# The quantised feed-forward stage: straight-line tiles on five engines, SiLU and rounding offsets on ScalarE

**Profiler page.** One profiled execution on the slowest core, in us unless ns is written; L12 is line 12 of the kernel. 1 busy time (PEld: TensorE's weight loads), 2 busy tenths in 40 slices (PEclk: granted clock), 3 DMA queues, 4 the chain that ended last, 5 costly groups with the idle time before them and its releaser, 6 DMA issues. The chain is left out here.

```text
span 1638.9 us, 32066 instructions
## 1 busy us (share of the span) xinstructions
PE 1256.9 (77%) x10835; PEld 962.7 (59%) x10843; DVE 1268.1 (77%) x3559; ACT 868.7 (53%) x1803; POOL 592.3 (36%) x790
## 2 busy tenths in 40 slices
PE   0879999999998699998568687857999999524423
PEld 0857767777776477775346465635777777412213
DVE  6568888888885399997445554538999999659986
ACT  0744554455553355553235253547999999453423
POOL 3014444444443355553000010135667676200013
PEclk9989999999998799997558777978999999856755
DMA  3100000000000100000400000000000000000002
GB/s 107 30 1 1 1 0 0 0 0 0 0 0 1 44 21 24 20 18 13 145 1 2 2 2 1 3 13 7 14 14 17 14 14 16 14 0 0 0 26 77
DMA packets 30220, 27.23 MB, mean 17 GB/s; under 512 B 3836, under 2 KB 27295, under 8 KB 30114
## 3 DMA queue, kind: packets, MB, share of 16 engines
q1 hardware_dynamic: 27728, 23.70, 4.9%
q10 hardware_dynamic: 2386, 2.15, 0.4%
HBM read 21.65 MB, written 4.19 MB: 16 GB/s over the span
## 5 line engine op out<-in xcount | busy, mean ns | idle before, releaser
L1000 POOL TENSOR_TENSOR g_var_eps<-g_mv,g_eps 128x8 f32<-128x8 f32 x8 | 1.6, 203 | 283.1 <-DVE g_mv L1251 283.1
L407 ACT ACTIVATE a_y<-a_y,a_ym,a_yr 128x224 f32<-128x224 f32 x64 | 33.2, 565 | 87.1 <-POOL a_ym L335 87.1
L399 ACT ACTIVATE a_th<-a_cv 128x512 f32<-128x512 f32 x32 | 20.2, 630 | 98.0 <-DVE a_cv L593 98.0
L498 PEld LDWEIGHTS a_p<-a_xdt,a_mix 64*64 64x64 f32 x2048 | 62.4, 135 | 15.7 <-issue 15.7
L1501 PE MATMUL d_p<-d_hc,e_gate_up 128*128 128x256 f32 x256 | 70.2, 397 | 1.8 <-ACT d_hc L1452 0.8
L1517 PE MATMUL d_p<-e_down,d_mm 128*128 128x128 f32 x512 | 70.4, 280 | 1.3 <-DVE d_mm L1601 1.3
L451 PE MATMUL a_p<-a_mix,a_after 128*128 128x512 f32 x128 | 70.7, 635 | 0.7 <-ACT a_mix L377 0.7
L320 POOL TENSOR_TENSOR a_xdt<-a_xt,a_edt 128x448 f32<-128x448 f32 x32 | 30.8, 961 | 110.1 <-ACT a_xt L402 109.5
L1508 PE MATMUL d_p<-d_hc,e_gate_up 128*128 128x256 f32 x256 | 69.4, 394 | 0.1
L593 DVE SCALAR_TENSOR_TENSOR a_cv<-a_pad,a_convh,a_th 128x256 f32<-128x256 f32 x128 | 59.0, 482 | 10.3 <-ACT a_th L391 8.0
L498 PE MATMUL a_p<-a_xdt,a_mix 64*64 64x28 f32 x2048 | 65.7, 217 | 1.0 <-issue 0.4
(11 more groups left out here) (292 smaller groups left out, 4356.7 us busy)
## 6 DMA issues: line engine op xcount, KB each, us to landing
b_ctxT<-in_ctxT SPq DMA_DIRECT2D x32, 128.0 KB, 2.0
c_f<-in_f SPq DMA_DIRECT2D x4, 1024.0 KB, 12.7
d_ctxT<-in_ctxT SPq DMA_DIRECT2D x32, 128.0 KB, 2.0
out_x<-g_X SPq DMA_DIRECT2D x16, 256.0 KB, 2.3
a_w_in<-in_w_in SPq DMA_DIRECT2D x1, 516.0 KB
c_result<-in_wvT ACTq DMA_DIRECT2D x1, 512.0 KB, 5.1
c_result<-in_wout ACTq DMA_DIRECT2D x1, 512.0 KB, 7.2
e_gate_up<-in_gate_up SPq DMA_DIRECT2D x1, 512.0 KB, 5.7
```

The source lines that it names most:

```text
L407: ins = act.activation(y[:, h, j, :], y[:, h, j, :], ACT.Identity, scale=yr[:, h, j:j + 1], bias=ym[:, h, j:j + 1])
L498: ins = pe.matmul(flat(lo[:, :, :])[rows, at:at + HP], mix[rows, h, j, q, :], xdt[rows, h, j, HP * q:HP * q + HP], start=True, stop=True)
```

**Starting point.**

| what | value |
|---|---|
| measured, median of 3 | 1646.46 us (1639.92 to 1648.59) |
| profiled execution: its own time, its span | 1640.73 us, 1638.9 us |
| first rounding of the up loop waits for | the first maximum, whose 16 reductions run 1450.8 to 1460.0 us |
| up loop | about 1463 to 1566.6 us |
| down loop | 1568.0 to 1638.9 us |
| starts of two following VectorE roundings in the down loop | 1600.13 and 1607.66 us |
| 1480 to 1500 us: busy VectorE, TensorE, ScalarE, GpSimd | 19.78, 7.95, 8.31, 0.00 us; TensorE clock 0.75 |
| 1590 to 1610 us: the same | 16.46, 8.22, 5.87, 8.64 us; TensorE clock 0.50 |
| ScalarE in the stage, mean of one: tanh 128x512, conversion to bf16 128x512, conversion 128x1536 | 687, 597, 1475 ns |

**Task.**

```python
def _ste_round(v):
    return v + jax.lax.stop_gradient(jnp.round(v) - v)
def _act_fake_quant(x, clip_factor):
    scale = jax.nn.sigmoid(clip_factor) * jnp.max(jnp.abs(x)) / QMAX
    return jnp.clip(_ste_round(x / scale), -QMAX - 1.0, QMAX) * scale
...
xq = _act_fake_quant(x, clip_x[0])                       # x: layernorm of the residual stream
gate = jnp.einsum('bsh,ih->bsi', xq, _weight_fake_quant(w_gate))
up = jnp.einsum('bsh,ih->bsi', xq, _weight_fake_quant(w_up))
h = _act_fake_quant(jax.nn.silu(gate) * up, clip_down[0])
return jnp.einsum('bsi,hi->bsh', h, _weight_fake_quant(w_down))
```

**Patch.** Both loops become straight-line code: a helper lays the steps of all 16 tiles out in a fixed interleaving, each tile 200 slots behind the one before it. Rounding by the large constant moves from VectorE to ScalarE in both loops. Tanh and two VectorE products per chunk become SiLU on ScalarE and one product. `hid` is laid out tile by tile, so that a tile's 3 x 512 values are contiguous. Each chunk has its own pair of PSUM banks, and the transposes and down products share two more. In the down loop VectorE takes the offset off and applies the upper limit while it converts from f32 to bf16, then applies the lower limit in bf16; the ScalarE conversion goes. A fill of the last chunk's 32 unused partitions over all rows (6.88 us) goes as well.

```diff
...
-def weave(lag, at, step):
+def weave(lag, at, step, tiles=NTILE):
     last = max(at.values())
     due = set(at.values())
-    for now in range((NTILE - 1) * lag + last + 1):
-        for t in range(max(0, (now - last + lag - 1) // lag), min(NTILE, now // lag + 1)):
+    for now in range((tiles - 1) * lag + last + 1):
+        for t in range(max(0, (now - last + lag - 1) // lag), min(tiles, now // lag + 1)):
             if now - t * lag in due:
...
-    PAIRS = NTILE // 2
+    DEEP = 4
+    LAG = 200
+    AT = {"round": 0, "clip": 40, "qT": 66, "xq": 130, "g0": 164, "g1": 200, "s0": 212, "g2": 236, "s1": 246,
+          "h0": 250, "s2": 280, "h1": 284, "h2": 318, "peak": 360}
+    DOWN = {"round": 0, "high": 150, "low": 250, "down": 320, "scale": 500, "sum": 570}
...
-        hid = m.sb("hid", [P, NC_, NSUB * P])
+        hid = m.sb("hid", [P, NTILE, NC_, TILE])
...
-        gs, hs, both = m.sb("gs", [P, NC_]), m.sb("hs", [P, NC_]), m.sb("both", [P, NC_])
-        q32 = m.sb("q32", [P, 2, 2, TILE])
+        gs, us = m.sb("gs", [P, NC_]), m.sb("us", [P, NC_])
+        q32 = m.sb("q32", [P, 2, TILE])
         xq = m.sb("xq", [P, 2, TILE], BF16)
-        th = m.sb("th", [P, 2, 2, TILE])
+        silu = m.sb("silu", [P, NC_, TILE])
+        q16 = m.sb("q16", [P, 2, NC_ * TILE], BF16)
...
-        pb = [[m.ps(f"p{h}{k}", [P, SUBS, P]) for k in range(4)] for h in range(2)]
+        pt = [m.ps(f"t{k}", [P, SUBS, P]) for k in range(2)]
+        pg = [[m.ps(f"g{c}{k}", [P, SUBS, P]) for k in range(2)] for c in range(NC_)]
...
-        y2 = [norm[:, 12 * h:12 * h + 12, :].rearrange("p (c j) e -> p c (j e)", c=NC_) for h in range(2)]
+        y2 = [norm[:, 12 * k:12 * k + 12, :].rearrange("p j e -> p (j e)") for k in range(DEEP)]
+        scaled = norm[:, 12 * DEEP:12 * DEEP + 2 * SUBS, :].rearrange("p (k j) e -> p k j e", k=2)
...
+            def down(k, t, h):
+                if k == DOWN["sum"]:
+                    pool.wait_ge(s_ps, t + 1)
+                    xs = G.X[:, t * SUBS:t * SUBS + SUBS, :]
+                    pool.tensor_tensor(xs, xs, scaled[:, t % 2, :, :], ALU.add).then_inc(s_sum, 1)
+
+            everywhere(0)
+            everywhere(1)
+            weave(LAG, DOWN, down, NTILE)
...
-            with act.Fori(0, PAIRS) as i:
-                for h in range(2):
-                    t = 2 * i + h
-                    need(act, s_qT, t + 1)
-                    act.activation(xq[:, h, :], flat(pb[h][0][:, :, :]), ACT.Copy, bias=-MAGIC).then_inc(s_xq, 1)
+                act.activation(wT[:, k, :, :], pg[k][0][:, 0:NC_, :], ACT.Copy, bias=-MAGIC)
+            act.activation(wdT[:, 0:2, :], pg[2][0][:, 0:2, :], ACT.Copy, bias=-MAGIC)
+            act.activation(wdT[0:KC[2], 2, :], pg[2][0][0:KC[2], 2, :], ACT.Copy, bias=-MAGIC)
+            act.activation(row[:, :], pg[2][1][:, 0, :], ACT.Copy).then_inc(s_wc, 1)
+            act.wait_ge(s_row, 2)
+
+            def step(k, t, h):
+                if k == AT["round"]:
+                    need(act, s_clp, t - 1)
+                    act.activation(q32[:, t % 2, :], wide(norm[:, t * SUBS:t * SUBS + SUBS, :]), ACT.Identity,
+                                   scale=sinv[:, 0:1], bias=magic[:, :]).then_inc(s_round, 1)
+                if k == AT["xq"]:
+                    act.wait_ge(s_qT, t + 1)
+                    act.activation(xq[:, t % 2, :], flat(pt[t % 2][:, :, :]), ACT.Copy, bias=-MAGIC).then_inc(s_xq, 1)
                 for c in range(NC_):
-                    for h in range(2):
-                        n = 2 * NC_ * i + 2 * c + h + 1
-                        need(act, s_gu, n)
-                        k = KC[c]
-                        act.activation(th[0:k, h, c % 2, :], flat(pb[h][(1, 3, 1)[c]])[0:k, :], ACT.Tanh,
-                                       scale=hs[0:k, c:c + 1]).then_inc(s_th, 1)
-
-            def turn_down(i):
-                for h in range(2):
-                    need(act, s_hr, 4 * i + h + 3)
-                    act.activation(hq[:, h, :, :], y2[h], ACT.Copy, bias=-MAGIC).then_inc(s_hq, 1)
-
-            turn_down(0)
-            with act.Fori(1, PAIRS) as i:
-
-                need_apart(act, s_out, 2 * i, G.passed_act)
-                turn_down(i)
+                    if k == AT[f"s{c}"]:
+                        act.wait_ge(s_gu[c], t + 1)
+                        act.activation(silu[:, c, :], flat(pg[c][0][:, :, :]), ACT.Silu,
+                                       scale=gs[:, c:c + 1]).then_inc(s_silu[c], 1)
+
+            def down(k, t, h):
+                if k == DOWN["round"]:
+                    need(act, s_high, t - DEEP + 1)
+                    act.activation(y2[t % DEEP], wide(hid[:, t, :, :]), ACT.Identity, scale=sinv[:, 1:2],
+                                   bias=magic[:, :]).then_inc(s_hr, 1)
+
+            weave(LAG, AT, step, NTILE)
+            act.wait_ge(s_scale, 7)
+            weave(LAG, DOWN, down, NTILE)
...
-            with pe.Fori(0, PAIRS) as i:
-                for h in range(2):
-                    need(pe, s_round, 4 * i + h + 3)
-                    for j in range(SUBS):
-                        ins = pe.transpose(pb[h][0][:, j, :], q32[:, h, 1, P * j:P * j + P], G.ident[:, :])
+
+            def step(k, t, h):
+                if k == AT["qT"]:
+                    need(pe, s_xq, t - 1)
+                    pe.wait_ge(s_clp, t + 1)
+                    for j in range(SUBS):
+                        ins = pe.transpose(pt[t % 2][:, j, :], q32[:, t % 2, P * j:P * j + P], G.ident[:, :])
                     ins.then_inc(s_qT, 1)
                 for c in range(NC_):
-                    for h in range(2):
-                        if c == 0:
-                            need(pe, s_xq, 2 * i + h + 1)
-                        if c == 2:
-                            need(pe, s_hid, 2 * NC_ * i + h + 1)
-                        k = KC[c]
-                        for o, b in enumerate(((1, 2), (3, 0), (1, 2))[c]):
-                            ins = pe.matmul(flat(pb[h][b][:, :, :]), wT[:, o, c, :], xq[:, h, :], start=True, stop=True)
-                        ins.then_inc(s_gu, 1)
-
-            def down(i):
-                for h in range(2):
-                    need(pe, s_hq, 2 * i + h + 1)
+                    if k == AT[f"g{c}"]:
+                        pe.wait_ge(s_xq, t + 1)
+                        need(pe, s_hid[c], t)
+                        for o in range(2):
+                            ins = pe.matmul(flat(pg[c][o][:, :, :]), wT[:, o, c, :], xq[:, t % 2, :], start=True, stop=True)
+                        ins.then_inc(s_gu[c], 1)
+
+            def down(k, t, h):
+                if k == DOWN["down"]:
+                    need(pe, s_ps, t - 1)
+                    pe.wait_ge(s_hq, t + 1)
                     for j in range(SUBS):
                         for c in range(NC_):
-                            k = KC[c]
-                            ins = pe.matmul(pb[h][0][:, j, :], hq[0:k, h, c, P * j:P * j + P], wdT[0:k, c, :],
+                            n = KC[c]
+                            ins = pe.matmul(pt[t % 2][:, j, :], hq[0:n, t % 2, c, P * j:P * j + P], wdT[0:n, c, :],
                                             start=c == 0, stop=c == NC_ - 1)
                     ins.then_inc(s_out, 1)
-            down(0)
-            with pe.Fori(1, PAIRS) as i:
-
-                need_apart(pe, s_ps, 2 * i, G.passed_pe)
-                down(i)
+            weave(LAG, AT, step, NTILE)
+            weave(LAG, DOWN, down, NTILE)
...
-            dve.memset(hid[KC[2]:, 2, :], 0.0).then_inc(s_am0, 1)
+            dve.memset(magic[:, :], MAGIC).then_inc(s_am0, 1)
...
-            dve.tensor_scalar(hs[:, :], gs[:, :], 0.5, None, ALU.mult).then_inc(s_scale, 1)
+            dve.tensor_scalar(us[:, :], wscale[:, NC_:2 * NC_], scale[:, 0:1], None, ALU.mult).then_inc(s_scale, 1)
             dve.wait_ge(s_scale, 4)
-            dve.scalar_tensor_tensor(both[:, :], wscale[:, NC_:2 * NC_], scale[:, 0:1], hs[:, :],
-                                     ALU.mult, ALU.mult).then_inc(s_row, 1)
+            dve.memset(us[KC[2]:, 2:3], 0.0).then_inc(s_row, 1)
             dve.wait_ge(s_row, 2)
-            def rounding(i):
-
-                for h in range(2):
-                    dve.tensor_scalar(q32[:, h, 0, :].rearrange("p (j e) -> p j e", j=SUBS),
-                                      norm[:, bass.ds((2 * i + h) * SUBS, SUBS), :], sinv[:, 0:1], MAGIC,
-                                      ALU.mult, ALU.add).then_inc(s_round, 1)
-                for h in range(2):
-                    need(dve, s_round, 4 * i + h + 1)
-                    dve.tensor_scalar(q32[:, h, 1, :], q32[:, h, 0, :], HIGH, LOW, ALU.min, ALU.max).then_inc(s_round, 1)
-
-            def hidden(i):
-
+            def step(k, t, h):
+                if k == AT["clip"]:
+                    need(dve, s_qT, t - 1)
+                    dve.wait_ge(s_round, t + 1)
```

(141 more changed lines are left out.)

**Forecast.** VectorE was taken to bound both loops; 27 us saved in the up loop and 28 in the down loop, 55 us less 1 for a possible SiLU table load, gave 1592 us, range 1576 to 1610.

**After the run.** Change in run time: -3.0%.

The changed kernel takes 1596.92 us (median of 4 runs, 1593.25 to 1600.60) where the kernel before takes 1647.53 us (4 runs, 1639.92 to 1650.05). The ratio is 0.970, with a 95% interval of 0.966 to 0.974. The profiled execution took 1594.1 us, that of the kernel before 1640.73. The two traces differ by 46.6 us in span, the medians by 50.6; what is more is within the spread of the runs.

What follows compares the result with a forecast made beforehand.

Steps and rivals of the forecast that it cites:

- A saving underestimated by 5 us in the up loop: Up loop: 76 us after the change instead of about 103, so 27 us saved.
- one overestimated by 12 us in the down loop: Down loop: 43 us after the change instead of about 71, so 28 us saved.
- The tile of the up loop: Up loop: 4.4 us a tile taken, with VectorE's own instructions at 4.1 to 4.2 us, against 6.33 before.
- a TensorE that might come near VectorE: Up loop: TensorE's products, transposes and wait for the conversion take 4.7 us a tile at worst, 3.5 at full clock.
- table load for SiLU: ScalarE: loading the function table for SiLU may cost 1.3 us.
- the down loop's tile: Down loop: VectorE's two limits and scaling bound a tile at 2.0 to 2.5 us; 2.2 us used.
- the upper limit: Down loop, VectorE: the first limit takes 0.91 us a tile if the f32 rate holds.
- the lower one in bf16: Down loop, VectorE: the second limit, in bf16, takes 0.45 to 0.91 us a tile.
- GpSimd's 1.25 us a tile: Down loop: GpSimd needs 1.25 us a tile, below VectorE's bound of 2.0 to 2.5 us.
- the 43 us that the forecast gave this loop: Down loop: 16 tiles at 2.2 us plus 8 us for filling, the last tile and its store.
- The danger named in the prediction: Both loops: engines wait at every tile, whole chain paid 16 times, 128 and 78 us, 1678 us; chance of slower 0.02.
- The fill of 6.88 us: Ahead of the loops: the removed fill lies under ScalarE's normalisation and saves nothing.

**Why the prediction was right in sum and wrong in one of its two loops.**

The prediction was 1592 us with a range of 1576 to 1610; measured were 1596.92 us. The direction and the bound were right, and VectorE is the engine that sets both loops: the up loop, which makes the hidden values of 16 tiles, and the down loop, which quantises them and brings them back to the residual stream. The sum was close in part by luck. A saving underestimated by 5 us in the up loop covers part of one overestimated by 12 us in the down loop; and the traces show 48.0 us saved in the two loops where 55 were forecast, while the medians, by the spread of the runs, are 50.6 us apart.

**The main cause of the gain: VectorE has less to do per tile in the up loop.** The largest part is the second product per chunk, three a tile, that SiLU makes needless. With SiLU alone put into the kernel before, the time fell to 1620.5 us (ratio 0.985) and the up loop from 105.1 to 83.2 us; with tanh and two products per chunk put back into the changed kernel it rose to 1620.8 us and the up loop from 73.3 to 101.3 us. So between 21.9 and 28.0 of the 31.8 us saved there hang on that one exchange. In the steady beat the work that left VectorE accounts for all of it: the three products are worth 1.79 us a tile and the rounding moved to ScalarE 0.40 (half of the 0.80 us between the starts of a pair's roundings and its clips), together 2.19, and the tile became 2.14 us shorter. The order and the bank pairs aren't needed to explain that beat. The straight-line code does differ in what SiLU brings with it: in the old paired loop, with SiLU alone, ScalarE loaded a function table 16 times, 1.28 us each, eight of them right ahead of a pair's first SiLU, and VectorE waited 11.6 us for SiLU in all, where it had waited 4.2 us for tanh. In the changed kernel it is one load. How much of the difference between 21.9 and 28.0 us that makes was not isolated.

**The tile of the up loop was sized a little too long.** I allowed 4.4 us, for a TensorE that might come near VectorE. A tile took 4.19 us, the upper end of the 4.1 to 4.2 us of VectorE's own instructions, and VectorE waited for no other engine in the steady part. The up loop saved 31.8 us where 27 were forecast. ScalarE's rounding of 512 values took 0.80 us and its SiLU 0.69, which makes 3.5 us a tile with the conversion, again under VectorE. The 1.28 us table load for SiLU, put at 1.3, came in the fill of the loop, inside VectorE's 1.57 us wait for the first SiLU.

**The step that failed is the down loop's tile, put at 2.0 to 2.5 us as a sum of VectorE's own operations** (the upper and the lower limit that clip the hidden values, and the scaling of the result)**.** It took 3.02 us, so the loop saved 16.2 us where 28 were forecast. The terms themselves were right: 0.94 us for the upper limit (0.91 forecast), 0.56 for the lower one in bf16 while nothing disturbs it (0.45 to 0.91 forecast), 0.68 for the scaling. What was missing is that VectorE's limits and GpSimd's residual add take turns; GpSimd's 1.25 us a tile were counted as running beside VectorE. GpSimd waits 0.65 us for the upper limit, then the lower limit waits for GpSimd, and takes 1.51 us instead of 0.56: 0.95 us a tile, on 14 of the 16 tiles, 13.3 us. With the add moved to VectorE the lower limit took 0.55 us and the loop 47.8 instead of 55.2 us (kernel 1589.3 us); with the add left on GpSimd but cut to an eighth of its columns, 0.56 us, 2.06 us a tile and 40.9 us (kernel 1577.2 us). TensorE, ScalarE and the stores ran beside VectorE in both, so they aren't the cause. The 14.3 us between 55.2 and 40.9 are the 13.3 us and the 0.94 us by which the last add itself is shorter, and 40.9 is near the 43 us that the forecast gave this loop. (The medians of the two kernels are 19.7 us apart; the rest is not in this loop and lies in the spread of the runs.)

This agrees with the Trainium skill, "SBUF — State Buffer", section "Who interferes with whom": GpSimd's port pair is VectorE's second one, an instruction of VectorE that runs in a two-port mode and a GpSimd instruction exclude each other for a whole instruction, and TensorE and ScalarE wait for nobody. The traces agree on what they show of it: the same wait of 0.65 us for adds of 512 and of 64 columns, and a lower limit of 0.56 us on the two tiles where TensorE and ScalarE were the only partners. Which mode an instruction ran in, no trace here tells.

**The danger named in the prediction did not come.** The fixed interleaving would have made the kernel slower, 1678 us, had each tile paid its whole chain. Handing over between engines cost VectorE 5.1 us of idle time at the start of the up loop, in three waits for ScalarE (0.95, 2.60 and 1.57 us), and none in the steady part; before, it waited 4.2 us in that loop.

**The fill of 6.88 us was rightly counted as nothing.** Without it the time from the stage's first weight load to the first rounding is 38.2 us (1425.61 to 1463.81) against 38.4 before (1424.01 to 1462.40), since VectorE then waits for ScalarE's normalisation anyway.

**What stays open.** Of the 16.2 us of the down loop no run here parts the move of the rounding to ScalarE from the bf16 limits and the new layout. VectorE's rounding of 1.73 us a tile is gone from that loop, and with it a wait of 0.53 us a tile for ScalarE's conversion (1.07 us a pair). Against that stand 0.48 us for the second limit and 0.95 us for the turns with GpSimd, and a tile became 0.75 us shorter (3.77 to 3.02); small differences of the other operations make up the rest. The kernel before also had a stall at the start of its down loop:

```profile
1580.51 1.28 DVE L1911 TENSOR_TENSOR f_q<-f_p,f_rows 128x512 f32<-128x512 f32 x2
...
1588.67 2.48 POOL L1701 TENSOR_TENSOR g_X<-g_X,f_q 128x512 f32 x2 [21.42 <-issue]
...
1591.40 1.29 DVE L1911 TENSOR_TENSOR f_q<-f_p,f_rows 128x512 f32<-128x512 f32 x2 [3.27 <-POOL g_X L1701]
```

GpSimd's first add began at 1588.67 us though the product that it adds was finished at about 1581.2, and VectorE then waited 3.27 us for it, and 2.27 more at the end. In all, VectorE waited 12.9 us for ScalarE and GpSimd in that loop before and 2.8 us for ScalarE and TensorE after, so a good part of the 16.2 us is waiting that went away, and not work. That is read from rows and was not isolated.

**What to carry to other kernels.**

When an engine is full without gaps, the saving per tile is the durations that leave it, and the new order only has to keep it full: exchanging a function that needs repair work (tanh and a product) for the direct one (SiLU) was worth 22 us even in the old loop. Then look how often the new function's table is loaded: there it was twice a pair. Before adding up the durations of VectorE's fast elementwise operations, look at what GpSimd does at the same time: the two can take turns, and here the engine that bounds paid for it, 0.95 us a tile. An add of 0.6 us on VectorE was cheaper than the same add of 1.26 us on GpSimd, though VectorE was the fullest engine.

**What the runs showed of the hardware that was not expected.**

- Beside GpSimd's add, VectorE's bf16 limit of 128x1536 took 1.51 us instead of 0.56, and the add was recorded over 1.92 us instead of 1.26. The wait lies inside the add's record, and not in the idle time before it; it was 0.65 us for 512 columns as for 64 (0.97 against 0.32 us).
- The same add of 128x512 in f32 takes 1.26 us on GpSimd and 0.68 us on VectorE, of which 0.60 us go into the beat.
- The kernel before rounds 128x1536 values from its chunked buffer on VectorE, at 1.80 us a piece. Some of these ran beside GpSimd's add and some without it, with the same duration (1.801 to 1.814 us over all 16), and the adds beside them took 1.25 to 1.28 us, so not every VectorE operation takes turns with GpSimd. The operation that didn't is also the slow one: the upper limit goes over as many values in 0.94 us.
- ScalarE's rounding with a scale and an offset per partition took 1.66 us for 1536 values, where its plain conversion of as many took 1.48 us before.
- With SiLU in place of tanh in the paired hardware loop, ScalarE loaded a table twice in each of eight pairs (16 times 1.28 us); the straight-line loop loaded it once, and the loop with tanh never.
